# The warm-up of TensorE made of 140 dummy matmuls of 64 columns in place of 40 of 512

## The chip, the cores and the metric

The kernel runs on all 8 cores of one Trainium2 chip, one image of the batch on each; the cores exchange nothing. A time is in device microseconds of the slowest core. A core has five engines that run side by side and are ordered by semaphores alone: PE (TensorE, matmuls; PEld is its loading of the stationary operand), DVE (VectorE), ACT (ScalarE), POOL (GpSimd) and SP, which issues the transfers. PE's clock has two levels, 1.2 and 2.4 GHz; the profile gives the level that was granted as a share of 2.4 GHz.

## The reference, cut to what matters

```
x = x + conv3x3_mean(layer_norm_over_channels(x))   # 8 x 256 x 64 x 64, f32
t = tokens(x)                                       # one token per pixel, 256 channels
t = t + ffn(layer_norm(t))                          # reads some of the channels of a token
x = back_to_image(t)
# ffn: digits out of channels 16..63 and two operator channels -> 3 small layers of
# 80 x 80, with weights Wa or Ws by the operator -> one-hot digits and a carry,
# added into channels 64..80
```

The convolution is a mean over 3 x 3 pixels of each channel by itself, with zeros around the image.

## The kernel before

One core holds its image in SBUF twice: `x1` with 128 partitions (row, parity of the column) and 32 slots of 256 channels, and `xin` with 33 slots, shifted by one column. The convolution over rows is a matmul with a band matrix (`bandf` in f32 for the first 9 groups of two slots, `band` in two f16 parts for the other 7); the neighbour in the column direction is the second matmul into the same bank. A group is 2 f32 matmuls of 512 columns, each of which the trace records as two passes with a weight load each, so 4 records a group.

The stages of a group: the slots of `xin` arrive (SP issues all loads at the start, line 357), DVE takes their statistics (line 428), ACT and DVE make scale and shift of them and normalise `xin` (lines 896 and 262), PE convolves (`convolve`, line 1081), DVE adds the result to `x1` (`add_convolution`, line 438) and takes the statistics of the sum (line 443). Behind that stand, by chunks of several groups, the tests against a threshold (`marks`, line 536), the features, three layers on PE, and the results that go out.

Every engine's program is one straight list, written out by hand. On DVE the order around the start is: statistics of the chunks 0 to 2 of `xin`, then the additions of groups 0 and 1, then the root and gain of chunk 2, the statistics of the sums, the addition of group 2, and so on. Convolutions go through two banks of PSUM, so group g waits for the addition of group g - 2 (line 1078).

PE has nothing to convolve until the first slots are loaded and normalised. In that time it runs `WARM` dummy matmuls (line 1061) on the tile `blank`, which DVE sets to zero in its first instruction (line 412). Their result lies in the bank `BANK_Y` and is read by nothing; the first use of that bank writes over it. No semaphore is signalled by them; the first convolution (line 1081, first wait on line 1067) stands right behind them in PE's list.

Of the kernel before, what the change touches and what calls it, by code (L numbers as in the profile page):

```python
# [7 lines left out]
BF16 = mybir.dt.bfloat16  # L8
# [10 lines left out]
P = 2 * H  # L19
# [10 lines left out]
B_MAX = max(hi - lo for lo, hi in B_CHUNKS)  # L30


WARM = 40

PIECES = ((0, 3),) + tuple((j, j + 2) for j in range(3, IN_SLOTS, 2))

# [49 lines left out]
BANK_CONV, BANK_FT, BANK_L1, BANK_L2, BANK_Y = 0, 2, 3, 5, 7  # L86
# [35 lines left out]
def build(nc, xin_d, x_d, weights_d, cst_d, band_d, bandf_d, out_d):  # L122
    with ExitStack() as ctx:
        def sb(name, shape, dt):
            return ctx.enter_context(nc.sbuf_tensor(name, shape, dt))
# [50 lines left out]
        val = sb("val", [P, SLOTS, NV], BF16)  # L176
        feat = sb("feat", [P, SLOTS, P], BF16)
        featT = sb("featT", [P, SLOTS * P], BF16)
        blank = sb("blank", [P, 512], BF16)
        h1 = sb("h1", [P, QUADS, 512], F32)  # L180
        h2 = sb("h2", [P, QUADS, 512], F32)
        h2r = sb("h2r", [P, 512], F32)
# [9 lines left out]
        ps = ctx.enter_context(nc.psum_tensor("ps", [P, 8, 512], F32))  # L192
# [864 lines left out]
        def _(pe):  # L1057

            pe.wait_ge(blank_set, 1)
            for _ in range(WARM):  # L1060
                pe.matmul(ps[:, BANK_Y, :], blank[:, 0:P], blank[:, :], start=True, stop=True)  # L1061


            def convolve(gr):
# [253 lines left out]
```

## Time and profile before

| | us |
|---|---|
| median of 3 runs (lowest, highest) | 84.08 (83.92, 84.6) |
| the profiled execution, its own time | 84.96 |
| span of its slowest core, first to last instruction | 83.2 |
| spans of its 8 cores | 81.9 to 83.2 |

| engine | busy us of 83.2 |
|---|---|
| PE | 69.0 |
| PEld | 31.1 |
| DVE | 59.6 |
| ACT | 57.3 |
| POOL | 40.0 |

The busy time of PE holds 10.7 us of the dummy matmuls. A matmul's record runs from its start to a modelled end, so records of matmuls that follow one another overlap: what counts is the distance from start to start. Before the first change of the clock in an execution the profile's clock column reads 1.00 whatever the matmuls show, so the distance between their starts is what tells the level there.

### The profile page before, as it was taken

The page shows a single profiled execution, that of the slowest core. Times are in us where ns is not written, and L with a number is a line of the kernel's source. Part 1 is how long each engine was busy: PE and PEld are TensorE (multiplying, and loading weights), DVE is VectorE, ACT ScalarE, POOL GpSimd, SP SyncE. Part 2 cuts the span into 40 slices and gives each one's busy share as a digit, 9 for nine tenths or more (in the row PEclk, how much of TensorE's full clock was granted, in tenths as well). Part 3 has the DMA queues.
Part 4 walks back from the last instruction along what each step waited for, and adds up shares of the span by engine and source line. Part 5 has one row for each costly group of instructions (what it writes and reads, how often), then busy time and mean ns, then how long its engine had stood idle before and what let it go on. Part 6 is the DMA issues. An engine that isn't in the chain of part 4 may idle for free.

```text
span 83.2 us, 1332 instructions; the slowest of 8 cores (81.9 to 83.2 us)
## 1 busy us (share of the span) xinstructions
PE 69.0 (83%) x356; PEld 31.1 (37%) x356; DVE 59.6 (72%) x186; ACT 57.3 (69%) x121; POOL 40.0 (48%) x116
## 2 busy tenths in 40 slices
PE   4999972999948599969988899969999999999200
PEld 1344421344223043434345343336452553666100
DVE  1124991786996999999995799987899919610650
ACT  6000229340299699999997999969899986897300
POOL 7200000211000469964899436948817888538800
PEclk9999999659999999999999999999999999999975
DMA  1969999999999995000600000000000099998175
GB/s 12 255 105 279 315 309 310 333 347 309 327 335 358 304 277 222 30 12 0 189 0 0 0 0 4 0 0 0 8 0 0 4 271 282 288 283 260 59 227 167
DMA packets 10519, 13.47 MB, mean 162 GB/s; under 512 B 400, under 2 KB 8976, under 8 KB 9872
## 3 DMA queue, kind: packets, MB, share of 16 engines
q1 hardware_dynamic: 10512, 13.39, 54.0%
q8 instruction: 3, 0.05, 0.2%
q14 instruction: 4, 0.03, 0.1%
HBM read 9.19 MB, written 4.19 MB: 161 GB/s over the span
## 4 chain that ended last, share of the span: by engine, by line
PE 34%; DVE 21%; POOL 13%; DMA 11%; ACT 8%; issue 6%; SPq 3%; POOLq 0%; DVEq 0%
DMA consts<-cst 11%; PE ps L1128 10%; PE ps L1081 6%; ACT xin L896 5%; POOL feat L342 4%; DVE out_stat L443 4%; PE ps L1152 4%; PE ps L1147 3%; DVE x L438 3%; DVE in_stat L428 3%; PE ps L1137 3%; PE ps L1117 3%; PE ps L1086 2%; DVE g L536 2%; DVE nlo L276 1%
## 5 line engine op out<-in xcount | busy, mean ns | idle before, releaser
L1081 PE MATMUL ps<-xin,bandf 128*128 128x512 f32 x36 | 18.4, 656 | 4.6 <-ACT xin L896 3.6
L1128 PE MATMUL ps<-h,wsb 128*128 128x384 f32 (+2 forms) x40 | 17.2, 527 | 0.0
L428 DVE BATCH_NORM_STATS2 in_stat<-xin 128x6 f32<-128x512 f32 x17 | 11.1, 690 | 7.8 <-DMA xin<-xoff 7.7
L896 ACT ACTIVATE xin<-xin,norm_shift,norm_gain 128x256 f32<-128x256 f32 x25 | 13.2, 590 | 4.4 <-DVE norm_shift L491 4.4
L912 ACT ACTIVATE x<-x,shift,gain 128x256 f32<-128x256 f32 x24 | 13.0, 597 | 0.0
L1081 PEld LDWEIGHTS ps<-xin,bandf 128*128 128x128 f32 x36 | 7.0, 206 | 14.8 <-issue 11.9
L438 DVE TENSOR_TENSOR x<-ps,x 128x512 f32<-128x512 f32 x16 | 10.8, 676 | 2.4 <-PE ps L1086 1.3
L1061 PE MATMUL ps<-blank 128*128 128x512 bf16 x40 | 10.7, 436 | 1.2 <-DVE blank L412 1.2
L939 ACT ACTIVATE h<-ps 128x384 f32<-128x384 f32 (+2 forms) x20 | 10.3, 513 | 1.6 <-PE ps L1128 1.2
L443 DVE BATCH_NORM_STATS2 out_stat<-x 128x6 f32<-128x512 f32 x16 | 10.8, 690 | 0.0
L932 ACT ACTIVATE h<-ps 128x384 f32<-128x384 f32 (+2 forms) x20 | 9.3, 505 | 0.2
L299 POOL TENSOR_TENSOR ut<-x,out_stat 128x12 f32<-128x12 f32 (+2 forms) x5 | 1.5, 291 | 15.9 <-DVE shift L530 15.9
L885 ACT ACTIVATE in_root<-in_stat,eps 128x8 f32<-128x8 f32 (+2 forms) x5 | 1.5, 297 | 10.0 <-DVE in_stat L428 10.0
L1128 PEld LDWEIGHTS ps<-h,wsb 128*128 128x128 f32 x40 | 6.6, 190 | 4.4 <-issue 3.9
L1061 PEld LDWEIGHTS ps<-blank 128*128 128x128 bf16 x40 | 4.3, 109 | 7.1 <-issue 2.5
L558 DVE STREAM_TRANSPOSE yt<-ps 128x192 f32<-128x192 f32 (+2 forms) x5 | 1.9, 388 | 6.9 <-PE ps L1152 6.9
L342 POOL TENSOR_TENSOR feat<-val,msk 128x198 bf16<-128x198 bf16 (+2 forms) x10 | 6.3, 657 | 0.4
L774 POOL TENSOR_TENSOR w_rest<-wsb,w 128x256 f32<-128x256 f32 x1 | 0.7, 669 | 11.7 <-ACT w L869 11.7
L1117 PE MATMUL ps<-featT,w 128*128 128x192 bf16 (+2 forms) x40 | 5.7, 253 | 0.5 <-ACT featT L923 0.3
L1086 PE MATMUL ps<-nhi,band 128*128 128x512 f16 x14 | 5.3, 379 | 0.9 <-DVE x L438 0.9
L1117 PEld LDWEIGHTS ps<-featT,w 128*128 128x128 bf16 x40 | 3.2, 98 | 6.0 <-issue 2.2
L1086 PE MATMUL ps<-nlo,band 128*128 128x512 f16 x14 | 5.3, 379 | 0.0
(89 smaller groups left out, 110.2 us busy)
## 6 DMA issues: line engine op xcount, KB each, us to landing
xin<-xoff SPq DMA_DIRECT2D x3, 1024.0 KB, 14.8
x<-x SPq DMA_DIRECT2D x2, 1024.0 KB, 19.3
out<-x SPq DMA_DIRECT2D x4, 512.0 KB, 4.2
x<-x SPq DMA_DIRECT2D x2, 768.0 KB, 18.4
out<-x SPq DMA_DIRECT2D x4, 384.0 KB, 2.9
xin<-xoff SPq DMA_DIRECT2D x1, 512.0 KB, 7.2
x<-x SPq DMA_DIRECT2D x1, 512.0 KB, 24.0
out<-x SPq DMA_DIRECT2D x2, 256.0 KB, 2.4
```

Source lines behind the costliest of these rows:

```text
L342: ins = eng.tensor_tensor(by_part[:, :, 0:PARTS, m * NV:(m + 1) * NV], over(val[:, lo:hi, :].unsqueeze(2), shape), over(mask, shape), ALU. ...
L428: in_st.count(v.bn_stats(in_stat[:, j:j + 2, :].rearrange("p w n -> p (w n)"), xin[:, j:j + 2, :].rearrange("p w c -> p c w")))
L438: v.tensor_tensor(cols, ps[:, BANK_CONV + gr % 2, :].rearrange("p (w c) -> p w c", w=GROUP), cols, ALU.add).then_inc(x1_done, 1)
L443: out_st.count(v.bn_stats(out_stat[:, gr * GROUP:(gr + 1) * GROUP, :].rearrange("p w n -> p (w n)"), x1[:, gr * GROUP:(gr + 1) * GROUP, :] ...
L896: eng.activation(xin[:, j, :], xin[:, j, :], ACT.Identity, bias=norm_shift[:, j:j + 1], scale=norm_gain[:, j:j + 1]).then_inc(n_ready[piec ...
L912: ins = eng.activation(x1[:, k, :], x1[:, k, :], ACT.Identity, bias=shift[:, k:k + 1], scale=gain[:, k:k + 1])
L939: act.activation(h2[:, q, 0:width_of(b)], ps[:, BANK_L2 + q % 2, 0:width_of(b)], ACT.Relu).then_inc(h2_ready, 1)
L1061: pe.matmul(ps[:, BANK_Y, :], blank[:, 0:P], blank[:, :], start=True, stop=True)
L1081: ins = pe.matmul(bank, bandf[:, i, :], xin[:, k + i:k + i + GROUP, :], start=i == 0, stop=i == 1)
L1086: ins = pe.matmul(bank, band[:, i, :], src[:, k + i:k + i + GROUP, :], start=n == 0, stop=n == 3)
L1117: ins = pe.matmul(ps[:, BANK_L1 + q % 2, m * half:(m + 1) * half], w1[:, m, :], featT[:, at:at + half], start=True, stop=True)
L1128: pe.matmul(ps[:, BANK_L2 + q % 2, 0:width_of(b)], w2[:, 0:MAIN], h1[:, q, 0:width_of(b)], start=True, stop=True).then_inc(l2_done, 1)
```

## The change

The number of dummy matmuls goes from 40 to 140 and each streams 64 columns of `blank` in place of 512, so 8,960 columns in all in place of 20,480. Each still loads the same 128 x 128 stationary operand. `blank` shrinks from 512 to 128 columns.

```diff
-WARM = 40
+WARM, WARM_COLUMNS = 140, 64
...
-        blank = sb("blank", [P, 512], BF16)
+        blank = sb("blank", [P, P], BF16)
...
             for _ in range(WARM):
-                pe.matmul(ps[:, BANK_Y, :], blank[:, 0:P], blank[:, :], start=True, stop=True)
+                pe.matmul(ps[:, BANK_Y, 0:WARM_COLUMNS], blank[:, 0:P], blank[:, 0:WARM_COLUMNS], start=True, stop=True)
```

Nothing else in any engine's list changes.

## Rows read from the trace of the kernel before

**Rows 1.** Spans and mean granted clock of three of the cores.

```profile
core 1: 83.1 us, clock 0.962
...
core 5: 83.2 us, clock 0.961
...
core 7: 82.4 us, clock 0.987
```

**Rows 2.** Timeline of PE, core 5: start, length, engine, line, tiles, [idle before, releaser].

```profile
1.18 10.69 PE L1061 MATMUL ps<-blank 128*128 128x512 bf16 x40 [1.18 <-DVE blank L412]
14.13 2.64 PE L1081 MATMUL ps<-xin,bandf 128*128 128x512 f32 x4 [2.26 <-ACT xin L896]
```

**Rows 3.** The same view, start of the convolutions on cores 0, 1, 2, 4, 6, 7.

```profile
13.80 3.67 PE L1081 MATMUL ps<-xin,bandf 128*128 128x512 f32 x8 [1.08 <-ACT xin L896]
...
14.06 6.23 PE L1081 MATMUL ps<-xin,bandf 128*128 128x512 f32 x10 [2.16 <-ACT xin L896]
...
13.55 3.67 PE L1081 MATMUL ps<-xin,bandf 128*128 128x512 f32 x8 [1.84 <-ACT xin L896]
...
13.02 3.67 PE L1081 MATMUL ps<-xin,bandf 128*128 128x512 f32 x8 [1.30 <-ACT xin L896]
...
13.24 3.67 PE L1081 MATMUL ps<-xin,bandf 128*128 128x512 f32 x8 [0.45 <-ACT xin L896]
...
13.71 3.67 PE L1081 MATMUL ps<-xin,bandf 128*128 128x512 f32 x8 [1.75 <-ACT xin L896]
```

**Rows 4.** Stretches of 1 us on core 5, line 1081: busy, clock, DMA, GB/s.

```profile
15.00:16.00 1.00, 1.00 (x3) 0.48 (x2) 0.63 0.96 324
16.00:17.00 1.00, 1.00 (x2) 0.38 (x2) 0.50 1.03 366
...
18.00:19.00 1.00, 1.00 (x3) 0.43 (x2) 0.66 1.04 342
19.00:20.00 1.00, 1.00 (x4) 0.47 (x3) 1.00 0.91 265
```

**Rows 5.** Timeline of DVE on core 5: additions of groups 0, 1, and first marks.

```profile
17.61 0.69 DVE L438 TENSOR_TENSOR x<-ps,x 128x512 f32<-128x512 f32 x1
...
19.53 0.69 DVE L438 TENSOR_TENSOR x<-ps,x 128x512 f32<-128x512 f32 x1 [1.05 <-PE ps L1081]
...
27.93 0.55 DVE L536 TENSOR_TENSOR g<-x,thr 128x384 bf16<-128x384 f32 x1
```

**Rows 6.** The same on core 7: addition of group 1, first marks.

```profile
18.83 0.63 DVE L438 TENSOR_TENSOR x<-ps,x 128x512 f32<-128x512 f32 x1
...
27.17 0.55 DVE L536 TENSOR_TENSOR g<-x,thr 128x384 bf16<-128x384 f32 x1
```

**Rows 7.** Timeline of PEld on core 5, weight loads of the dummy matmuls.

```profile
4.56 0.15 PEld L1061 LDWEIGHTS ps<-blank 128*128 128x128 bf16 x1 [0.28 <-issue]
4.99 6.38 PEld L1061 LDWEIGHTS ps<-blank 128*128 128x128 bf16 x30 [0.28 <-issue]
```

**Rows 8.** The same on core 0.

```profile
6.28 0.15 PEld L1061 LDWEIGHTS ps<-blank 128*128 128x128 bf16 x1 [0.28 <-issue]
6.70 5.53 PEld L1061 LDWEIGHTS ps<-blank 128*128 128x128 bf16 x26 [0.28 <-issue]
```

**Rows 9.** Transposes of 128 columns on PE, core 5: groups by shape, and the timeline.

```profile
L1102 PE MATMUL ps<-identb,feat 128*128 128x128 bf16 x32 | 2.6, 219 | 1.2 <-POOL feat L342 1.2
...
61.72 0.50 PE L1102 MATMUL ps<-identb,feat 128*128 128x128 bf16 x6
```

**Rows 10.** Timeline of DVE on core 5, its first four instructions.

```profile
0.85 0.27 DVE L412 MEMSET blank<- 128x256 uint32 x1 [0.85 <-PEq L1293]
1.07 0.06 DVE L413 MEMSET eps<- 128x1 f32 x1
...
3.94 0.70 DVE L428 BATCH_NORM_STATS2 in_stat<-xin 128x6 f32<-128x512 f32 x1 [2.80 <-DMA xin<-xoff]
```

## The prediction

> **What bounds the kernel now.** I read the cores first, because the time is that of the slowest one. Two of the eight are late: cores 1 and 5 end at 83.1 and 83.2 us, the other six at 81.9 to 82.4, and the two late ones have the lowest mean clock, 0.962 and 0.961 [rows 1]. Next I looked for the stretch in which they lose it. On core 5 the granted clock drops to 0.50 at about 15.3 us and is back at about 18.7 [rows 4]; core 1 does the same. In that stretch PE runs the first convolutions: ten records take 6.23 us on core 1, while on a core whose clock holds eight take 3.67 [rows 3].
>
> Does that matter for the end? Follow DVE. On core 5 the addition of group 1 waits 1.05 us for PE and starts at 19.53 [rows 5]; on core 7, whose clock held, it starts at 18.83 [rows 6]. That is 0.70 us, the first marks stand 0.76 us apart (27.93 and 27.17), and the spans differ by 0.8 us (83.2 and 82.4) [rows 1, 5, 6]. From the addition of group 1 on, then, the program runs as one block of 83.2 - 19.53 = 63.7 us on core 5 and 82.4 - 18.83 = 63.6 on core 7: what PE loses in groups 0 and 1, beyond DVE's slack, reaches the end whole.
>
> How big is that slack? On core 5 DVE was idle for 1.05 us ahead of the addition of group 1, so with a full clock it could have started at about 18.5.
>
> Last I looked at what comes ahead of the convolutions. The dummy matmuls start at 1.18 and end at 11.87 on core 5. The first convolution waits for ACT's normalised slots, not for PE, on every core, and starts between 13.02 and 14.13 [rows 2, 3]. The idle time of PE between the two is 2.16 and 2.26 us on the cores whose clock fell, and at most 1.84 on the six where it held (that on core 2, 0.45 on core 6) [rows 2, 3]. **The gap between warm-up and first convolution is what decides the clock there.**
>
> **The change, part by part.**
>
> *The memset.* A quarter of `blank` is set: its 0.27 us [rows 10] goes to something between 0.06 (one column) and 0.27; I take 0.12. PE starts up to 0.2 us earlier, at work that nothing reads; DVE itself then waits until 3.94 for the first load [rows 10]. Worth nothing, and without that cover 0.2 us at most.
>
> *The length of the warm-up.* No row shows a matmul of 64 columns. At the low level, as at the start, 512 columns go at 0.43 us from start to start (4.56, 4.99), which is 1.2 GHz; behind the rise 30 loads take 6.38 us, so 0.22 each, 2.4 GHz [rows 7]. By columns alone one of 64 costs 53 ns low and 27 ns high. From above: transposes of 128 columns, each with a weight load of its own, go at (0.50 - 0.22)/5 = 56 ns at the high level [rows 9]; half as many columns can't take longer, and at the low level I double that to 112. That 56 is 128 columns at 2.4 GHz (53 ns) and 3 ns more, so the load hides behind the stream; hence I take values near the lower end, 53 low and 35 high.
>
> The clock rises where the loads stop standing apart: at about 5.0 us on core 5 and 6.7 on core 0 [rows 7, 8], so after 3.8 to 5.5 us of dense work. With the chosen values, core 5 does 3.8/0.053 = 72 of the 140 before the rise and 68 x 0.035 = 2.4 us after it, and ends at 7.4; core 0 does 104 and 36, and ends at 8.0. With the lower bounds 6.8 to 7.7; with the upper 34 and 106 x 0.056 on core 5, 10.9, and 49 and 91 on core 0, 11.8. If the clock should not rise at all on this stream, 140 x 0.053 = 7.4 us end at 8.6. In every one of these the warm-up ends earlier than now (11.87 and 12.7).
>
> *The gap.* The first convolution does not move, as ACT releases it. The gap becomes 13.0 to 14.1 less 7.4 to 8.0, so 5 to 6.7 us, on all eight cores, against the 2.16 us that were enough on core 1. I expect the clock at 0.50 on every core at or before its first convolution.
>
> *How long it stays low.* Two rows bear on it: 3.8 to 5.5 us of dense work at the start of the kernel before the rise [rows 7, 8], and the 3.4 us on core 5 [rows 4], where the fall came after the convolutions had begun. For a start in the cold I take the first, 3.8 to 5.5.
>
> *The cost.* Groups 0 and 1 take 3.67 us at the high level [rows 3]. At half the clock half of the low stretch is lost: 1.9 to 2.75 us. This rule fits core 5: 3.67 + 3.4/2 = 5.37, and the addition came 19.53 - 14.13 = 5.40 after the start [rows 2, 5]. So the addition of group 1 starts 5.6 to 6.4 us after the first convolution, 6.0 in the middle. For a late core (14.1) that is 20.1, for one at 13.5 it is 19.5. With the block of 63.65 the spans are 83.7 (83.3 to 84.2 by the bounds) and 83.2.
>
> *The sum.* On the profiled execution: 83.7 + (84.96 - 83.2) = 85.5, 0.5 above its own 84.96. But that execution lies 0.9 above the median of the runs, 84.08, and it is one in which two cores had lost the clock; its undisturbed cores end by 82.4, and 82.4 + 1.76 = 84.2 is the median. So the usual execution now pays nothing, and the changed one pays on every core every time. With the latest start of an execution between 13.8 and 14.1, 13.95 + 6.0 + 63.65 + 1.76 = **85.3 us** for the median, 1.2 above 84.08; this case alone reaches from 84.8 (13.8 and 5.6) to 85.9 (14.1 and 6.4).
>
> **The rivals.** About 1% (0.84 us) is what a measurement of this kernel can tell from no change.
>
> *Within 1%: the loss is not there or not seen* (0.26). Either the small matmuls cost more than their columns, 76 ns on the mean, so that 140 last the 10.7 us of today: 84.1. Against it stand the 56 ns of the transposes. Or the clock rises soon after the convolutions begin, so that only 1 us or so of slack is used up: late cores end as core 5 does now, 83.2 + 1.76 = 84.9 at worst. For it speaks core 5, whose 3.4 us low cost the end 0.8. The Trainium skill ("TensorE: Matmul & The Clock Gate", section "Back-to-back issue gap") states 81 ns a matmul for a stream of weight loads and matmuls at 128 columns; by that figure 140 would take an estimated 11.3 us and end at 12.5, and the time would stay at 84.1. The trace has 56 ns for that shape and differs.
>
> *Faster: the warm-up runs on until the convolutions* (0.06). If a small matmul took (13.0 - 1.2)/140 = 84 to (14.1 - 1.2)/140 = 92 ns, the gap would close, cores 1 and 5 would keep their clock, and all end by 82.4. That gives back the 0.8 us by which they end late: 84.2 where such an execution is now at 84.96, and 83.3 if the median holds the loss too. It needs more than the 56 ns of the row at the high level, or a clock that stays low at over 84 ns.
>
> *Much slower: PE still in its warm-up when the slots are ready* (0.03). At 112 ns for all 140 it ends at 16.9; the first convolution is 2.8 us late on a late core and still cold: about 88.
>
> **How the numbers follow.** My forecast (84.8 to 85.9) has 0.65, the same-case 0.26, the faster one 0.06, the much slower one 0.03. Slower by over 1% is above 84.92: nearly all of the forecast and the last rival, 0.66; within 1% 0.28, which takes in a little of the forecast's low end; faster 0.06. The range of 84.2 to 86.2 reaches into the same-case and 0.3 above the forecast, for first convolutions that start later than 14.1; it leaves out the faster rival, the same-case at its lowest and the much slower one, some 2 in 10.
>
> **What would show it.** The last dummy matmul should start by 9 us and the distance between starts be near 53 ns early and 30 to 40 late. The idle time of PE ahead of line 1081 should be 5 us or more on all cores, with releaser ACT. The clock column should read 0.50 at 14 to 17 us on all eight. The wait of the addition of group 1 for PE should grow from 1.05 to 1.5 us or more on late cores and appear on the others, and span less start of that addition should stay at 63.6 to 64. It would be wrong if the warm-up still ended past 11 us, if the clock held across a gap of 5 us, or if the later block shrank when it starts later.

## The result, and the profile after

| | us |
|---|---|
| before, median of 6 runs (lowest, highest) | 84.2 (83.92, 84.7) |
| after, median of 6 runs (lowest, highest) | 86.38 (85.82, 87.47) |
| ratio after to before, 95% interval | 1.0224 (1.0177 to 1.0271) |
| predicted median, and range | 85.3, 84.2 to 86.2 |

The change makes the kernel 2.2% slower. By the ratio the time is 84.2 x 1.0224 = 86.1 us; the ratio rests on fast executions alone and leaves out the two slowest of the six (87.2 and 87.47 us), which the median of 86.38 holds. The forecast was the right way, but 0.8 us short of 86.1, and that is more than half of the 1.2 us of loss that it gave. So the profile has to answer two questions: did the clock do what was said, and where do the other 0.8 us come from?

The changed kernel's timeline of PE (start, length, engine, line, tiles, [idle before, releaser]) on core 6, which answers to [rows 2] and [rows 3]:

```profile
0.98 6.36 PE L1061 MATMUL ps<-blank 128*128 128x64 bf16 x140 [0.98 <-DVE blank L412]
13.65 8.62 PE L1081 MATMUL ps<-xin,bandf 128*128 128x512 f32 x13 [6.31 <-ACT xin L896]
```

The warm-up ends at 7.3 us. PE idles 6.31 us until ACT's slots arrive at 13.65, the same place as before. On the eight cores of this execution that idle time is 5.4 to 7.7 us. The granted clock of that core over the first convolutions (stretch, PE and PEld busy, clock, DMA, GB/s), the answer to [rows 4]:

```profile
12.00:13.00 1.00, 0.00 (x0) 0.00 (x0) 0.74 1.08 342
14.00:15.00 1.00, 1.00 (x2) 0.46 (x2) 0.50 0.93 297
...
18.00:19.00 1.00, 1.00 (x3) 0.43 (x2) 0.50 1.03 358
19.00:20.00 1.00, 1.00 (x4) 0.47 (x3) 0.85 1.01 349
```

The clock falls inside the gap, near 12.5, and stays at 0.50 until about 19.3: 5.7 us of the convolutions. All eight cores show such a stretch. DVE on the same core, the answer to [rows 5]:

```profile
20.17 0.69 DVE L438 TENSOR_TENSOR x<-ps,x 128x512 f32<-128x512 f32 x1 [1.78 <-PE ps L1081]
...
28.57 0.55 DVE L536 TENSOR_TENSOR g<-x,thr 128x384 bf16<-128x384 f32 x1
```

The addition of group 1 waits 1.78 us for PE, in place of 1.05 on core 5 before. By the rule of the prediction it should start at 13.65 + 3.67 + 5.7/2 = 20.17, which it does. The kernel was profiled once more beside the experiments; there the cores end like this (span, mean clock):

```profile
core 0: 84.4 us, clock 0.937
core 1: 83.3 us, clock 0.939
core 2: 82.6 us, clock 0.951
...
core 6: 84.0 us, clock 0.932
core 7: 83.8 us, clock 0.941
```

The mean clock is lower on all of them than on the two slow cores of [rows 1]. This execution took 86.73 us, 2.33 above its longest span. Before, that distance is 1.76, and so the second question has its first hint: in some executions part of the time does not lie in the span at all.

### The profile page after: what moved, and what is told of

The parts are those of the page before. It is cut to its first block, busy times and chain, and to the rows that moved or that the text cites. A ratio compares the mean times of both kernels' runs of the same rounds, so it can differ in the third digit from the quotient of the medians.

```text
span 83.9 us, 1532 instructions; the slowest of 8 cores (82.6 to 84.3 us)
## 1 busy us (share of the span) xinstructions
PE 65.8 (78%) x456; PEld 33.6 (40%) x456; DVE 59.5 (71%) x186; ACT 57.3 (68%) x121; POOL 40.1 (48%) x116
## 4 chain that ended last, share of the span: by engine, by line
PE 35%; DVE 21%; POOL 13%; DMA 10%; ACT 8%; issue 6%; SPq 2%; POOLq 0%; DVEq 0%
PE ps L1128 10%; DMA consts<-cst 10%; PE ps L1081 8%; ACT xin L896 5%; POOL feat L342 4%; DVE out_stat L443 4%; PE ps L1152 4%; PE ps L1147 3%; DVE in_stat L428 3%; DVE x L438 3%; PE ps L1137 3%; PE ps L1117 3%; PE ps L1086 2%; DVE g L536 2%; SPq L357 1%
## 5 line engine op out<-in xcount | busy, mean ns | idle before, releaser
L1081 PE MATMUL ps<-xin,bandf 128*128 128x512 f32 x36 | 19.5, 689 | 8.7 <-ACT xin L896 7.6
L1081 PEld LDWEIGHTS ps<-xin,bandf 128*128 128x128 f32 x36 | 7.5, 221 | 19.1 <-issue 16.2
L1061 PE MATMUL ps<-blank 128*128 128x64 bf16 x140 | 6.4, 223 | 1.0 <-DVE blank L412 1.0
L1061 PEld LDWEIGHTS ps<-blank 128*128 128x128 bf16 x140 | 6.2, 120 | 1.0 <-DVE blank L412 1.0
## 6 DMA issues: line engine op xcount, KB each, us to landing
x<-x SPq DMA_DIRECT2D x2, 1024.0 KB, 19.3
```

What stands on the lines that cost most here:

```text
L1061: pe.matmul(ps[:, BANK_Y, 0:WARM_COLUMNS], blank[:, 0:P], blank[:, 0:WARM_COLUMNS], start=True, stop=True)
L1081: ins = pe.matmul(bank, bandf[:, i, :], xin[:, k + i:k + i + GROUP, :], start=i == 0, stop=i == 1)
```

## The experiments

Ratios are to the kernel before on the same chip, with 95% intervals. "Over the span" means an execution's time less its longest span. A packet is one transfer of the DMA engines.

**300 matmuls of 64 columns: the old end of the warm-up with thin matmuls.**

```diff
-WARM, WARM_COLUMNS = 140, 64
+WARM, WARM_COLUMNS = 300, 64
```

> 300 dummy matmuls of 64 columns, so that the warm-up ends where it ended before. At 53 ns each up to the rise at about 5.4 us and 29 ns behind it they end at about 11.7 us. If the gap ahead of the first convolution is the cause: the gap is back to about 2 us, the clock holds on most cores, the addition of group 1 starts near 18.5, and the time is that of the kernel before, 84.2 us (ratio 0.995 to 1.01). Rival, thin matmuls as such do the harm (they hold the clock less well, or more instructions cost something later): 86 us or more, with the clock at 0.50 on most cores in spite of the short gap.

Measured: 87.8 us, 1.0429 (1.0367 to 1.0491): far above the 84.2 of the first theory, and within the rival's 86 or more. The timeline of PE on core 7 tells why:

```profile
0.98 8.12 PE L1061 MATMUL ps<-blank 128*128 128x64 bf16 x220 [0.98 <-DVE blank L412]
13.44 4.42 PE L1061 MATMUL ps<-blank 128*128 128x64 bf16 x80 [4.34 <-issue]
17.68 6.86 PE L1081 MATMUL ps<-xin,bandf 128*128 128x512 f32 x15
```

After 220 matmuls PE stands still for 4.34 us and waits for no semaphore ("issue"), on core 6 for 1.70, at the same 220 on all eight cores. Each dummy matmul is two instructions, a weight load and a matmul, so PE ran dry after 440 instructions of its list. The DMA view of that core has, within the first 20 us, two packets on a queue of their own:

```profile
q8 instruction: 2, 0.03, 0.6%
```

They hold instructions, 16 KB each, and come while the loads keep the 16 engines busy. On every core PE goes on 1.2 to 1.5 us after the first of the two has ended (on core 7 it ends at 12.08). So of the rival's two reasons it is the number of instructions. This neither confirms nor refutes the gap: the wait made a gap of its own and then held up the convolutions.

**350 of 64 columns: the gap closed with thin matmuls.**

```diff
-WARM, WARM_COLUMNS = 140, 64
+WARM, WARM_COLUMNS = 350, 64
```

> 350 dummy matmuls of 64 columns: the last one starts at 12.4 to 13.8 us, about where the first convolution becomes ready (13.0 to 14.2), so the gap closes to 1 us or less. If the gap decides: the clock holds on all eight cores, the addition of group 1 starts at 17.8 to 18.8 everywhere, the slowest span is 82.5 and the time 83.8 to 84.2 us (ratio 0.993 to 1.002). Rival, thin matmuls as such do harm: 86 us or more.

Measured: 91.07 us, 1.082 (1.0777 to 1.0863), again in the rival's range. PE on core 0:

```profile
0.98 9.17 PE L1061 MATMUL ps<-blank 128*128 128x64 bf16 x220 [0.98 <-DVE blank L412]
13.44 5.44 PE L1061 MATMUL ps<-blank 128*128 128x64 bf16 x128 [3.29 <-issue]
20.45 0.22 PE L1061 MATMUL ps<-blank 128*128 128x64 bf16 x2 [1.58 <-issue]
```

It runs dry twice: after 220, and after 128 more. 128 matmuls are 256 instructions, and one 16 KB packet for them is 64 bytes an instruction. The Trainium skill ("Runtime: NRT & Kernel Launch", section "Instruction fetch mechanics") states such blocks of 256 instructions, and the trace agrees. It also calls their cost mostly hidden; here it was 3.29 and 1.58 us on that core, and the measurement decides.

**18 matmuls of 512 columns: the old shape, ended early.**

```diff
-WARM = 40
+WARM = 18
```

> 18 dummy matmuls of 512 columns, the old shape but ended early: 10 at 0.43 us up to the rise, 8 at 0.22 behind it, so the last one starts at about 7 us, as in the changed kernel. If the gap is the cause: gap of 5 to 7 us, clock at 0.50 on all cores at the first convolution, 86.0 us (ratio 1.015 to 1.03). Rival, the 64 columns are the cause: 84.2 us.

Measured: 85.36 us, 1.0135 (1.0103 to 1.0168), a little under the expected 1.015. A second time, on another chip:

> 18 dummy matmuls of 512 columns once more, as the measure of the cold start alone on the same chip as the two others: ratio 1.010 to 1.017.

Measured: 85.45 us, 1.0136 (1.0081 to 1.019). PE on core 4 of the first of the two:

```profile
1.18 6.14 PE L1061 MATMUL ps<-blank 128*128 128x512 bf16 x18 [1.18 <-DVE blank L412]
13.22 9.16 PE L1081 MATMUL ps<-xin,bandf 128*128 128x512 f32 x14 [5.90 <-ACT xin L896]
```

The same early end, a gap of 5.9 us, and a loss without a single thin matmul: the gap costs about 1.15 us. That is close to the forecast's 1.2, but it is not the whole of what the change costs.

**No warm-up at all.**

```diff
-WARM = 40
+WARM = 0
```

> No dummy matmul at all. If a warm-up that ends 5 us or more ahead of the convolutions gives nothing, this equals the changed kernel: clock low from the first convolution for 3.4 to 6.8 us of its work, 86.0 us (ratio 1.015 to 1.03). If the 140 matmuls still give something, it is slower than that, above 1.03. If the clock is not the cause of the loss, 84.2 us.

Measured: 85.51 us, 1.0136 (1.0092 to 1.018), as with 18 x 512 and also under the expected 1.015. A warm-up that ends 5 us too early gives nothing that can be told. And the changed kernel, with its 140, is slower than none.

**46 matmuls of 512 columns: the gap closed with the old shape.**

```diff
-WARM = 40
+WARM = 46
```

> 46 dummy matmuls of 512 columns in place of 40: the warm-up ends 6 x 0.216 = 1.3 us later, at 13.0 to 14.1 us, and the gap ahead of the first convolution closes to under 1.2 us. If the gap decides the clock: no core shows 0.50 at 14 to 19 us, slowest span 82.5, time 83.8 to 84.1 us (0.995 to 1.0), a little faster than before and with less spread. Rival: the warm-up now holds up the first convolution on cores that were ready at 13.0, and it costs 0.5 us (1.005).

Measured: 84.59 us against 84.7, 0.9995 (0.9971 to 1.0018). No core shows the low clock among the convolutions, and spans run from 82.0 to 83.1. The clock is held everywhere, yet nothing is gained. There was something to gain: of the 19 executions of the kernel before on this chip, 16 have a core at a mean clock of 0.960 or less, and the three without take 84.42 to 84.44 us against the median of 84.7. But on some cores the longer warm-up is itself in the way (on core 1 it ends at 14.17 and the first convolution follows at 14.01, behind the last dummy's start); that this is what takes the gain is argued, not shown.

**157 matmuls of 128 columns: the old end, under the 440 instructions.**

```diff
-WARM, WARM_COLUMNS = 140, 64
+WARM, WARM_COLUMNS = 157, 128
```

> 157 dummy matmuls of 128 columns, 314 instructions, under the 440 at which PE ran dry with 64 x 300. At 107 ns up to the rise at about 5.4 us and 56 behind it they end at about 11.9 us, as before the change. If the gap alone decides: no stall, clock held on most cores, 84.2 us (0.995 to 1.005). If the early instruction fetch costs by itself (theory A): 84.8 us or more (1.007) in spite of the short gap. If thin matmuls hold the clock less well: 0.50 at 14 to 19 us on most cores and 1.012 or more.

Measured: 85.12 us against 84.7, 1.0029 (0.9985 to 1.0073). PE on core 3:

```profile
0.98 11.63 PE L1061 MATMUL ps<-blank 128*128 128x128 bf16 x157 [0.98 <-DVE blank L412]
13.87 3.67 PE L1081 MATMUL ps<-xin,bandf 128*128 128x512 f32 x8 [1.26 <-ACT xin L896]
```

There is no stop in 157 matmuls. Behind a short gap the first eight records take 3.67 us, the warm value of [rows 3]. Three of its cores, with gaps of 2.2 to 3.2 us, did show the low clock, as two of the kernel before did. So matmuls of 128 columns warm the clock as wide ones do, where the list does not run dry, and the early packet of instructions (at 11 to 13 us here) costs nothing that this run can tell.

**104 matmuls of 16 columns and 10 of 512: many instructions, early end.**

```diff
-WARM = 40
+THIN, WARM = 104, 10
...
-            for _ in range(WARM):
-                pe.matmul(ps[:, BANK_Y, :], blank[:, 0:P], blank[:, :], start=True, stop=True)
+            for n in [16] * THIN + [512] * WARM:
+                pe.matmul(ps[:, BANK_Y, 0:n], blank[:, 0:P], blank[:, 0:n], start=True, stop=True)
```

> 104 dummy matmuls of 16 columns, then 10 of 512: 228 instructions on PE (a weight load each) in place of 36 in the short warm-up of 18 x 512, but with the same end near 7 to 8.5 us. It asks why the changed kernel (1.022, 280 instructions) is 0.7 us slower than 18 x 512 (1.0135) with the same gap. Theory A: PE's early instruction fetch (a packet of 16 KB at 9 to 11 us in the trace, which 18 x 512 does not have there) comes in the way of the loads, and the first convolutions or DVE's statistics start later on some core: 1.02 or more. Theory B: the number of instructions costs nothing, and the 0.7 us are the phase of the clock: 1.010 to 1.016.

Measured: 86.47 us, 1.0178 (1.0111 to 1.0244), between the two theories, so this run does not tell them apart. Its slowest core in the profile began its convolutions at 14.34, later than any core of the kernel before (14.13 at the latest), and stayed low for most of 6 us, which the rule and the block price at 84.6 (14.34 + 3.67 + 2.9 + 63.7); over the span it lies 1.76 to 1.86, as before.

**The changed kernel again, on the same chip as the last three.**

> The changed kernel once more, on the same chip as the other three, for a profile in which its slowest core can be compared: 1.018 to 1.027 (85.8 to 86.6 us). Theory A (early fetch): the slowest core has its first convolution, or the addition of group 0, later than the 13.0 to 14.2 and 17.1 to 18.1 us seen so far. Theory B (clock alone): those stand as before and only the low stretch is long.

Measured: 86.69 us, 1.0264 (1.0191 to 1.0338). First convolutions start at 12.8 to 14.1 us, as before, so this run gives theory A, that the early packet delays the loads, nothing to stand on. The other profiles do not refute it: the latest first convolution of a profile starts at 14.06 to 14.61 us in the seven that have a packet between 7 and 13 us and no stop of PE, and at 13.67 to 14.13 in the five that have none. What stands out is the time over the span: 1.74, 1.91, 2.33 and 3.13 us in its four executions, where 48 executions of the kernel before, timed beside these experiments, have 1.73 to 1.84. The profile shows a packet of instructions at the very end of some cores. Core 7 there (stretch; PE, PEld, DVE, ACT, POOL busy; clock, DMA, GB/s), whose span is 83.8:

```profile
84.00:86.00 2.00, 0.00 (x0) 0.00 (x0) 0.00 (x0) 0.00 (x0) 0.00 (x0) 0.50 0.00 0
86.00:88.00 2.00, 0.00 (x0) 0.00 (x0) 0.00 (x0) 0.00 (x0) 0.00 (x0) 0.76 0.03 8
```

Nothing moves for 2 us behind the last store, and then 8 GB/s for 2 us, which is 16 KB. Which packet is it? PE's list has 765 recorded instructions before and 965 after. Its packets come one per 256 instructions, with borders at 440, 696 and then 952; so the 200 instructions more push the end of the list 13 instructions over one more border. A border near the end does not cost by itself: 18 x 512, with 721 instructions, passes the one at 696 and has a packet at 76.3 to 78.1 us on all 16 cores, 157 x 128, with 999, passes the one at 952 and has it at 76.1 to 78.6, and their executions lie 1.73 to 1.92 over the span.

**125 matmuls of 64 columns: thirty instructions fewer.**

```diff
-WARM, WARM_COLUMNS = 140, 64
+WARM, WARM_COLUMNS = 125, 64
```

> 125 dummy matmuls of 64 columns in place of 140: 30 instructions fewer on PE, the warm-up ends 0.45 us earlier, the gap and the cold start of the convolutions stay. In the changed kernel PE fetches its instructions in packets of 16 KB, one per 256 instructions, and a fourth one at 78 us (beside the last stores) or at 84 to 86 us (behind the last instruction); 30 instructions fewer should leave that one out. Theory C, that packet is what the changed kernel costs beyond the cold start: ratio 1.012 to 1.017 here, as with 18 x 512, every time 1.75 to 1.9 us above the longest span, and no 16 KB packet behind 70 us. Rival, the packet costs nothing and thin matmuls or their number do: 1.020 to 1.027, as with 140.

Measured: 85.81 us, 1.0191 (1.0135 to 1.0247); over the span 1.79 to 1.83 in all six executions. The DMA view of core 7 from 70 to 90 us has no instruction packet; the first queue line is followed by the issues:

```profile
q1 hardware_dynamic: 5835, 2.92, 50.7%
issues: line engine op xcount, KB each, median us to landing
```

With 140 on the same chip:

> The changed kernel on the same chip as the two others. Theory C: ratio 1.020 to 1.027, with a fourth 16 KB packet of instructions behind 76 us on every core, and some executions over 2 us above their longest span. If the difference to 18 x 512 was one of chips and phases: 1.012 to 1.017 here.

Measured: 86.83 us, 1.0261 (1.0199 to 1.0324); over the span 1.76, 1.77, 1.91, 2.84, 2.92 and 3.46. Thirty instructions fewer take the tail away, 1.0 us by the medians. The ratio of 125 lies above the expected 1.012 to 1.017, though its interval reaches into it: the longest spans are 83.4 to 84.6, against 83.2 to 84.3 with 18 x 512 on this chip, which six executions of each do not tell apart.

**The changed kernel's instructions without its cold start.**

Against the run with 104 and 10:

```diff
-THIN, WARM = 104, 10
+THIN, WARM = 110, 30
```

> 110 dummy matmuls of 16 columns and then 30 of 512: 140 in all, so PE has exactly the instructions of the changed kernel, but the warm-up ends at 11 to 12.6 us as before the change and the convolutions find a warm clock. It takes the cold start away and leaves the fourth 16 KB packet of instructions (behind 76 us). Theory C, the packet costs by itself: some executions over 2 us above their longest span, longest spans at 82.2 to 83.2, ratio 1.003 to 1.010. Rival, all of the loss is the cold start: no execution over 1.9 us above its span, ratio 0.997 to 1.003.

Measured: 85.57 us against 84.44, 1.0156 (1.0121 to 1.0191). The spans of its profiled execution (85.24 us) are those of a kernel whose clock held:

```profile
core 1: 82.4 us, clock 0.981
core 2: 81.8 us, clock 0.978
...
core 7: 82.6 us, clock 0.986
```

Yet it is 1.1 us slower, and nearly all of that is over the span: 2.05 to 3.45 us in all six executions. On core 0, span 81.6, the packet comes behind the end (stretch as above, then the queue's line for 82 to 90 us):

```profile
82.00:84.00 2.00, 0.00 (x0) 0.00 (x0) 0.00 (x0) 0.00 (x0) 0.00 (x0) 0.50 0.03 8
...
q8 instruction: 1, 0.02, 0.7%
```

140 matmuls, 280 instructions, warm clock: these instructions cost 1.1 us without any cold start, more than theory C asked (1.010 at most). With 228 of them, most of 16 columns too, no execution ended late, so it is not the thin matmuls as such.

## Why the prediction was right or wrong

*What bounds the start.* Right. The gap, not the shape of the matmuls, decides the clock: 18 x 512 and no warm-up at all lose 1.35% with no thin matmul, and 157 x 128 with a short gap lose nothing that can be told. The length of the gap is not all of it where it is short: the clock fell at 2.15 to 2.26 us on four cores, and held across 2.31 us on core 2 of the last experiment, whose first 14 convolution records take 6.35 us. And that the usual execution before pays nothing was too simple: in 29 of the 48 beside the experiments a core has a mean clock of 0.962 or less, as cores 1 and 5 of [rows 1] have.

*The memset.* Right: PE starts at 0.98 in place of 1.18, and nothing else moves.

*The length of the warm-up.* Right, at the lower bound: 53 ns from start to start at the low level and 29 at the high one (35 had been taken). It ends at 6.5 to 7.6 us (7.4 to 8.0). The rivals that needed 76 ns a matmul or more did not hold. Nor did the 81 ns at 128 columns that the Trainium skill ("TensorE: Matmul & The Clock Gate", section "Back-to-back issue gap") states for a stream of weight loads and matmuls: 157 x 128 went at 56 ns at the high level.

*The gap and the fall.* Right: 5.4 to 7.7 us, and the low clock on every core.

*How long it stays low.* The middle was right, the bounds were narrow. From the first convolution on, the low stretch is 2.9 to 6.1 us, 4.5 on the mean, on the 56 cores of seven profiles with an early end; 3.8 to 5.5 had been taken. The time goes by the slowest core, and with 140 x 64 its stretch was 5.9, 5.2 and 6.0 us: the upper end counts, not the middle.

*The cost.* Right, and the rule is sharper than thought: first start + 3.67 + half of the low stretch gives the start of the addition of group 1 to 0.03 us on 53 of those 56 cores. The program behind it runs as one block of 63.6 to 64 us on 50 of them. The cold start alone measures 1.0136, 1.15 us; 1.2 had been said.

*The sum.* Wrong in two terms that it took as fixed, the block of 63.65 us and the 1.76 us over the span. (As it is written it adds up to 85.36, not 85.3.) The 19.95 us for the addition of group 1 were nearly right: on the slowest cores of the three profiles with 140 x 64 it starts at 19.85, 20.20 and 20.42. But the block behind it, which was to stay at 63.6 to 64, takes 64.48, 64.17 and 64.15 us there. The excess lies behind the last instruction of DVE. In the profile of the result, the end of DVE's timeline and the span, on core 7 and then on core 6:

```profile
80.20 0.49 DVE L609 SCALAR_TENSOR_TENSOR x<-hot,x 128x64 f32<-128x64 f32 x2
...
core 7: 84.3 us, clock 0.937
...
80.50 0.48 DVE L609 SCALAR_TENSOR_TENSOR x<-hot,x 128x64 f32<-128x64 f32 x2
...
core 6: 83.9 us, clock 0.940
```

Core 7 has done its work 0.3 us before core 6 and yet ends 0.4 us after it. Its fourth packet of instructions starts at 78.5 us, among the last stores; that of core 6 starts at 86.2, behind the end. From DVE's last instruction to the end of the span the slowest cores of the three profiles take 3.64, 3.32 and 3.30 us, all with the packet at 78.5 to 79.5; those of the kernel before, of 18 x 512 and of no warm-up take 2.82 to 2.83. Of the 11 cores with the packet at 77 to 80 us six take 3.30 us or more, and of the 13 others none takes over 3.03.

The other term is the time over the span. Over the 16 executions of the changed kernel it is 2.26 us on the mean, 0.5 above the old value; alone, without a cold start, the 280 instructions cost 1.1 us (1.0156) by it. In the four executions on which the ratio of the result rests it is 1.94 on the mean, and their longest spans are 84.2 on the mean, against 83.64 over the ten executions of 18 x 512. So the 1.9 us (0.0224 x 84.2) are 1.15 for the cold start, some 0.55 for longer spans and some 0.15 over the span, the last two taken from runs on different chips. The step that failed is the same for both: the prediction counted PE's time and not its instructions. That each dummy matmul is two of them, that the 200 more push the end of the list over a border, and that a 16 KB packet is then fetched beside the last stores or behind the end, was not seen.

*Open.* That the packet holds up the last stores, or the end of the execution, is argued from where it lies; shown is that executions end late with the 280 instructions and not with 250. Why it falls beside the stores on some cores and behind the end on others, and why five of those 11 cores, and those of 18 x 512 with a packet at 76.3 to 78.1 us, lose little or nothing (2.81 to 3.20), no run tells. Open too is whether the early packet makes the latest convolution start later (theory A).

## What to carry to other kernels

A warm-up earns its place by when it ends: here one that stopped 5 us ahead of the first real matmul was worth as much as none, so size it in time at the level that it will run at, not in columns or matmuls. Make it of few wide matmuls, as each one also costs two instructions in PE's list: more of them than have been fetched make PE wait at once, and a border of 256 instructions that comes to lie just ahead of the list's end can cost at the other end of the program. When a time differs from its span by more than usual, look for transfers behind the last instruction.

## What the runs showed of the hardware that was not expected

PE can outrun its own instruction list: at 29 ns a pair it stood still after 440 instructions for 1.7 to 5.0 us on the 16 cores of two runs while the loads filled the DMA engines, and again 256 later for 1.1 to 3.7. In all 24 stops it went on 1.1 to 1.6 us after a 16 KB packet had ended. Matmuls of 16 columns with a weight load of their own went at 27 ns from start to start at the low level (the 512 columns behind them at 427), hardly less than 64 columns at the high level (29).
